# The product of u and the B row is written over the B row in PSUM, the scan reads it there, and other VectorE work of a step is put ahead of the product

## The chip, the cores and the metric

The kernel runs on one core of a Trainium2 chip. The metric is the device time of one execution in microseconds (us); lower is better. The kernel before was timed three times: 453.12, 454.28 and 461.84 us, median 454.28 us.

## The reference, cut to what matters

The input holds four images of 1024 tokens by 64 features. Each image goes through three blocks: a linear-attention token mixer (scores `q k^T`, multiplied element by element with a fixed 1024 x 1024 matrix, times the values, a projection and a PReLU), a state-space block with a residual and a layer norm, and a two-layer mixture of experts with a residual and a layer norm. The change lies in the recurrence of the state-space block:

```
delta = softplus(x_conv @ W_dt + b_dt)          # per token, 128 channels
u     = delta * x_conv
for n in range(16):                              # states
    decay_n = exp(delta * A[:, n])
    h_n[t]  = decay_n[t] * h_n[t-1] + u[t] * B_n[t]
    y      += h_n * C_n                          # C_n, B_n: one number per token
```

Channels lie on the 128 partitions, tokens along the free dimension. B_n is one row of 1024 numbers that every channel needs.

## The kernel before, in words

All synchronisation is written by hand: each engine has one list of instructions in program order and waits on named semaphores. The work is laid out in phases p = -1 to 5 of 16 steps each. Phase p scans image p (step n handles state n; k = 16p + n counts the scans, 64 in all), runs the head of image p + 1 (the token mixer, the projections, delta and u) and the tail of image p - 1 and, in its last steps, of p - 2 (output projection, layer norms, experts). So a step holds pieces of three images on each engine.

One scan step k on each engine:

- TensorE (PE), `states_in(k)` (line 383): two matmuls with a selector matrix spread row n of B over all partitions into `b_row`, a PSUM tile of 128 x 1024 that exists once. In step k PE issues `states_in(k + 1)` first (line 547), before anything else of that step. Before the change it waits there until the product k has been formed (`ub_ready`, line 391).
- VectorE (DVE), `drive(k)` (line 831): `ub = u * b_row`, one tensor_tensor of 128 x 1024 into one of two SBUF buffers `ub`. Then `scan_step(k)` (line 841): one tensor_tensor_scan over `decay` and `ub` into `h`, one of three buffers.
- ScalarE (ACT), `decay_of` (line 585): `decay` for k + 1, two buffers, free again when scan k - 1 is done.
- GpSimd (POOL), `weigh(k)` (line 739): `hc = h * c_row` once scan k is done; SP's queue brings `c_row` (C spread over the partitions) four steps ahead.
- PE, `states_out(k - 2)` (line 397): eight transposes of `hc` that add up in the PSUM tile `acc_y`.

The rest of PE's list in a step, always behind `states_in(k + 1)`: early tail work, `states_out(k - 2)`, the head's `head_part` (line 428; the matmuls into `acc_r` that use the `mixed` tile of the step before), late tail work (`last_part`, line 489), and last `scores(head, n)` (line 443), which fills both halves of the PSUM tile `work` with the scores that VectorE multiplies in the NEXT step. In steps 9 to 13 the place of the scores is taken by the convolution, gate, B/C and dt products.

VectorE's list in a step before the change: `drive(k)`; head pieces of steps 12, 13 and 15 (`states`, `step_sizes`, the sum for delta); the early tail pieces and `head_part` (line 849: two tensor_tensors `mixed = gam * work` in each of the steps 1 to 8, which wait for PE's scores); `scan_step(k)`; late tail pieces; PReLU in step 9; u in step 15. In the last scanning phase (p = 3) there is no head and the early tail pieces come behind the scan.

Of the kernel before, what the change touches and what calls it, by code (L numbers as in the profile page):

```python
# [18 lines left out]
ALU = mybir.AluOpType  # L19
# [3 lines left out]
P = 128  # L23
IMAGES = 4
T = 1024
# [70 lines left out]
def vit_layer(nc, xT, gammaT, packed, routed_w, route, out):  # L96
    with ExitStack() as ctx:
        def sb(name, shape, dt=F32):
            return ctx.enter_context(nc.sbuf_tensor(name, shape, dt))

        def ps(name, shape):
            return ctx.enter_context(nc.psum_tensor(name, shape, F32))

        def sem(name):
            return ctx.enter_context(nc.semaphore(name))
# [31 lines left out]
        delta = sb("delta", [P, 2, T])  # L137
        u = sb("u", [P, 2, T])
        decay = sb("decay", [P, 2, T])
        ub = sb("ub", [P, 2, T])  # L140
        h = sb("h", [P, 3, T])
        c_row = sb("c_row", [P, 4, T])
        hc = sb("hc", [P, 2, T])
# [12 lines left out]
        b_row = ps("b_row", [P, T])  # L156
# [57 lines left out]
        ub_ready = sem("ub_ready")  # L214
        scan_done = sem("scan_done")
# [22 lines left out]
        def step_of(p, n):  # L238

            head = p + 1 if p + 1 < IMAGES else None  # L240
            scan = p if 0 <= p < IMAGES else None
            return head, scan, last_steps(p, n), STEPS * p + n

        def work_use(image, use):
            return WORK_USES * image + use
# [30 lines left out]
        def tail_to_read(image, n, half_step):  # L276

            return tail_to_fill(image, n, EARLY) if half_step == LATE else tail_to_fill(image, n - 1, LATE)
# [65 lines left out]
        def _(pe):  # L344
# [38 lines left out]
            def states_in(k):  # L383

                b, n = k // STEPS, k % STEPS
                if n == 0:
                    pe.wait_ge(bc_split, b + 1)
                    if b == 0:
                        pe.wait_ge(s_sel, 1)
                if k:  # L390
                    pe.wait_ge(ub_ready, k)
                for i in range(2):
                    mm = nc.tensor.matmul(b_row[:, i * HALF:(i + 1) * HALF], sel[:, n, :],  # L393
                                          bc3[:, b % 2, i * HALF:(i + 1) * HALF], start=True, stop=True)
                mm.then_inc(b_ready, 1)
# [147 lines left out]
            for p in PHASES:  # L543
                for n in range(STEPS):
                    head, scan, last, k = step_of(p, n)
# [236 lines left out]
        def _(dve):  # L782
# [48 lines left out]
            def drive(k):  # L831

                b, n = k // STEPS, k % STEPS
                if n == 0:
                    dve.wait_ge(u_ready, b + 1)
                dve.wait_ge(b_ready, k + 1)
                if k >= 2:
                    dve.wait_ge(scan_done, k - 1)
                nc.vector.tensor_tensor(ub[:, k % 2, :], u[:, b % 2, :], b_row[:, :], ALU.mult).then_inc(ub_ready, 1)  # L839

            def scan_step(k):
                dve.wait_ge(ub_ready, k + 1)
                dve.wait_ge(decay_ready, k + 1)
                if k >= 3:
                    dve.wait_ge(hc_ready, k - 2)
                nc.vector.tensor_tensor_scan(h[:, k % 3, :], decay[:, k % 2, :], ub[:, k % 2, :], 0.0,  # L846
                                             ALU.mult, ALU.add).then_inc(scan_done, 1)

            def head_part(b, n):
# [81 lines left out]
            def last_part(b, n, half_step):  # L931
                use = tail_to_read(b, n, half_step)
                bank = None if use is None else tail_at(b, use)[0]
                if use in (USE_YT, USE_YT + 1):
                    at = slice((use - USE_YT) * HALF, (use - USE_YT + 1) * HALF)
                    dve.wait_ge(*tail_filled(b, use))
                    dve.wait_ge(work_read, work_use(b, USE_GATE) + 2)
                    nc.vector.tensor_tensor(yg[:, at], gate[:, b % 2, at], bank[:, :], ALU.mult)\
                        .then_inc(tail_taken(b, use)[0], 1)
                if use == USE_OUT1:  # L940

                    dve.wait_ge(*tail_filled(b, use))
                    nc.vector.scalar_tensor_tensor(out=yg[:, 0:HALF], in0=bank[:, :], scalar=const("b_out"),
                                                   in1=hT[:, b % 2, :], op0=ALU.add, op1=ALU.add)\
                        .then_inc(tail_taken(b, use)[0], 1)
                if use == USE_X1:
                    dve.wait_ge(*tail_filled(b, use))
                    norm(2 * b, 0, None, rows(bank[:, :]))
                if use in (USE_L1, USE_L1 + 1):
                    i = use - USE_L1  # L950
                    dve.wait_ge(*tail_filled(b, use))
                    for g in range(8 * i, 8 * i + 8):
                        at = GROUPS_IMG * b + g
                        op = nc.vector.tensor_scalar(f[:, g * GROUP:(g + 1) * GROUP],  # L954
                                                     bank[:, (g % 8) * GROUP:(g % 8 + 1) * GROUP],
                                                     group_b[:, 0, at:at + 1], 0.0, ALU.add, ALU.max)
                    op.then_inc(tail_taken(b, use)[0], 1)
                if use == USE_OUT2:
                    dve.wait_ge(*tail_filled(b, use))
                    dve.wait_ge(h1b_ready, b + 1)  # L960
                    nc.vector.tensor_tensor(ln_x[:, :], bank[:, :], h1b[:, :], ALU.add)\
                        .then_inc(tail_taken(b, use)[0], 1)
                    dve.wait_ge(*tail_taken(b, use))
                    norm(2 * b + 1, 0, None, rows(ln_x[:, :]))
                if (n, half_step) == (ln_at(b)[0] + 1, LATE):
                    norm(2 * b, 1, None)
                if (n, half_step) == (ln_at(b)[0] + 3, EARLY):
                    if b:
                        dve.wait_ge(h1b_ready, b)
                    norm(2 * b, 2, rows(h1[:, :]))  # L970
                if (n, half_step) == (ln_at(b)[1] + 1, LATE):
                    norm(2 * b + 1, 1, None)
                if (n, half_step) == (ln_at(b)[1] + 3, EARLY):
                    norm(2 * b + 1, 2, rows(res[:, :]))

            for p in PHASES:
                for n in range(STEPS):
                    head, scan, last, k = step_of(p, n)
                    if scan is not None:
                        drive(k)  # L980
                    if head is not None and n == 12:
                        states(head)
                    if head is not None and n == 13:
                        step_sizes(head)
                    if head == 0 and n == 13:

                        dve.wait_ge(bc_hi, 1)
                        nc.vector.tensor_tensor(qT[:, :], bc, bc3[:, 0, :], ALU.subtract).then_inc(bc_rest, 1)
                        dve.wait_ge(bc_mid, 1)
                        nc.vector.tensor_tensor(qT[:, :], qT[:, :], bc3[:, 0, :], ALU.subtract).then_inc(bc_rest2, 1)  # L990
                    if head is not None and n == 15:

                        dve.wait_ge(sp_step, 2 * head + 2)
                        nc.vector.tensor_tensor(delta[:, head % 2, :], delta[:, head % 2, :], sp_pos[:, :], ALU.add)\  # L994
                            .then_inc(delta_ready, 1)
                    if head is not None:
                        for b, m in last:
                            last_part(b, m, EARLY)
                        head_part(head, n)
                    if scan is not None:  # L1000
                        scan_step(k)
                    if head is None:
                        for b, m in last:
                            last_part(b, m, EARLY)
                    for b, m in last:
                        last_part(b, m, LATE)
                    if head is not None and n == 9:
                        prelu(head)
                    if head is not None and n == 15:

                        dve.wait_ge(delta_ready, head + 1)
                        nc.vector.tensor_tensor(u[:, head % 2, :], delta[:, head % 2, :], xc, ALU.mult)\
                            .then_inc(u_ready, 1)
                    if p == -1 and n == 1:
                        routes()
                    if p == -1 and n == 13:
                        group_bias()
# [65 lines left out]
```

## Time and profile before

| | |
|---|---|
| median of three runs | 454.28 us |
| the profiled execution | 453.12 us |
| its span (first to last instruction) | 451.3 us |
| VectorE busy | 392.6 us (87%), 391 instructions |
| TensorE matmul busy | 343.3 us (76%), 1499 instructions |
| GpSimd busy | 198.8 us (44%), 86 instructions |
| ScalarE busy | 161.0 us (36%), 234 instructions |
| mean granted TensorE clock | 0.859 of full speed |

The span is that of the instructions that the trace holds; the execution's own time lies 1.8 us above it. A line number is a line of the kernel before. "Busy" of an engine is a sum over its instructions; idle time of an engine counts only where some other engine then waits for it. The granted clock is a share of 2.4 GHz, and the engine runs at that or at 1.2 GHz. `ub`, `b_row`, `h`, `mixed`, `work`, `acc_y`, `acc_r` and `hc` in the rows are the tiles named above; some names in rows are shared by tiles that overlap in use.

### The profile page before, as it was taken

How to read it: one execution, taken by the hardware profiler on the slowest of the kernel's cores; microseconds unless marked ns; L12 is line 12 of the kernel's file. 1: busy time of each engine (PE TensorE's matmuls, PEld its weight loads, DVE VectorE, ACT ScalarE, POOL GpSimd, SP SyncE). 2: the span in 40 equal slices, each digit the busy share in tenths (PEclk: the TensorE clock that was granted, in tenths of full speed). 3: DMA queues.
4: the chain of work that ended last, by engine and by line, in shares of the span. 5: the costliest groups of instructions: out<-in, count | busy, mean ns of one | idle time of the engine just before them, and what ended most of it. 6: DMA issues, size and time to landing. Idle time of an engine off the chain costs nothing.

```text
span 451.3 us, 4528 instructions
## 1 busy us (share of the span) xinstructions
PE 343.3 (76%) x1499; PEld 204.7 (45%) x1520; DVE 392.6 (87%) x391; ACT 161.0 (36%) x234; POOL 198.8 (44%) x86
## 2 busy tenths in 40 slices
PE   8999679978477896786998776796694544966782
PEld 5423334434254442444874333356582233666572
DVE  3443799999998999999999999989999999998523
ACT  1202832226643322267272222376342222333032
POOL 7070044544784544357353333487444444544000
PEclk9999979989976999898699898898566685789596
DMA  8900513243224444232234343222144362212311
GB/s 297 384 1 23 192 46 136 98 131 122 100 87 132 149 149 141 93 116 99 94 126 138 100 151 116 94 97 80 63 158 130 108 185 96 93 49 70 93 49 23
DMA packets 33063, 52.02 MB, mean 115 GB/s; under 512 B 6608, under 2 KB 22992, under 8 KB 32784
## 3 DMA queue, kind: packets, MB, share of 16 engines
q1 hardware_dynamic: 32720, 50.60, 33.3%
q10 hardware_dynamic: 320, 1.13, 0.9%
q8 instruction: 12, 0.20, 0.2%
q14 instruction: 11, 0.09, 0.1%
HBM read 42.03 MB, written 1.31 MB: 96 GB/s over the span
## 4 chain that ended last, share of the span: by engine, by line
DVE 48%; PE 24%; issue 23%; ACT 3%; DMA 0%; DVEq 0%; SPq 0%
DVE h L846 15%; DVE ub L839 13%; PE work L450 5%; DVE mixed L866 4%; PE work L458 4%; PE work L380 3%; PE tail L529 2%; PE acc_y L404 2%; PE acc_r L438 2%; DVE f L954 2%; PE b_row L393 1%; DVE ln_s L923 1%; DVE delta L994 1%; DVE pre L873 1%; DVE hT L878 1%
## 5 line engine op out<-in xcount | busy, mean ns | idle before, releaser
L745 POOL TENSOR_TENSOR hc<-h,c_row 128x1024 f32<-128x1024 f32 x64 | 158.5, 2478 | 194.6 <-DVE h L846 162.3
L846 DVE TENSOR_TENSOR_SCAN h<-decay,ub 128x1024 f32<-128x1024 f32 x64 | 174.9, 2733 | 0.9
L594 ACT ACTIVATE decay<-delta,neg_a 128x1024 f32<-128x1024 f32 x64 | 73.2, 1147 | 164.2 <-DVE h L846 146.1
L393 PE MATMUL b_row<-bc,sel 128*128 128x512 bf16 x107 | 40.3, 446 | 68.0 <-DVE ub L839 65.2
L404 PE MATMUL acc_y<-pack,hc 128*128 128x128 f32 x512 | 81.3, 312 | 1.5 <-POOL hc L745 1.5
L404 PEld LDWEIGHTS acc_y<-pack,hc 128*128 128x128 f32 x512 | 73.2, 164 | 19.7 <-issue 8.9
L839 DVE TENSOR_TENSOR ub<-u,b_row 128x1024 f32<-128x1024 f32 x64 | 76.7, 1198 | 0.4 <-PE b_row L393 0.3
L450 PE MATMUL work<-qT,x_in 128*128 128x512 f32 x128 | 65.6, 637 | 0.0
L866 DVE TENSOR_TENSOR mixed<-gam,work 128x512 f32<-128x512 f32 x64 | 41.8, 680 | 17.2 <-PE work L450 17.2
L393 PEld LDWEIGHTS b_row<-bc,sel 128*128 128x128 bf16 x128 | 9.4, 104 | 102.9 <-DVE ub L839 90.9
L450 PEld LDWEIGHTS work<-qT,x_in 128*128 128x128 f32 x128 | 22.9, 199 | 33.1 <-issue 24.4
L438 PE MATMUL acc_r<-mixed,v_sb 128*64 128x512 f32 x128 | 36.9, 659 | 0.0
L529 PE MATMUL tail<-f,group_w 128*128 128x64 f32 x192 | 28.4, 313 | 1.7 <-DVE f L954 1.4
L529 PEld LDWEIGHTS tail<-f,group_w 128*128 128x128 f32 x192 | 27.9, 231 | 2.4 <-DVE f L954 1.8
L659 ACT ACTIVATE ln_q<-ln_x 128x512 f32<-128x512 f32 x8 | 5.0, 630 | 34.4 <-DVE ln_x L908 34.4
L600 ACT ACTIVATE mixed<-work,b_mc 128x512 f32<-128x512 f32 x8 | 5.5, 687 | 30.4 <-PE work L458 30.3
L380 PE MATMUL work<-mixed,pack 128*128 128x512 f32 x32 | 15.6, 611 | 0.1
L458 PE MATMUL work<-hT,w_mc 128*128 128x512 f32 x16 | 8.7, 671 | 8.0 <-DVE hT L878 8.0
L734 POOL TENSOR_TENSOR expert_w<-expert_w 128x2048 f32<-128x2048 f32 x2 | 9.0, 4524 | 12.5 <-DMA expert_w<-routed_w 12.5
L380 PE MATMUL work<-x_in,wqk 128*128 128x512 f32 x16 | 12.2, 906 | 0.7 <-DVE wvo L792 0.5
L887 DVE TENSOR_SCALAR mixed<-work,pack 128x512 f32<-128x512 f32 x8 | 6.0, 747 | 7.4 <-PE work L380 7.0
L763 POOL TENSOR_TENSOR h1b<-h,pack 128x512 f32<-128x512 f32 x4 | 5.2, 1312 | 15.3 <-DVE h L929 15.3
(118 smaller groups left out, 368.7 us busy)
## 6 DMA issues: line engine op xcount, KB each, us to landing
c_row<-c_dram SPq DMA_DIRECT2D x64, 512.0 KB, 3.7
group_w<-expert_w SPq DMA_DIRECT2D x64, 128.0 KB, 2.5
gam<-gammaT SPq DMA_DIRECT2D x8, 512.0 KB, 9.5
expert_w<-routed_w SPq DMA_DIRECT2D x1, 2048.0 KB, 16.6
x_in<-xT SPq DMA_DIRECT2D x4, 256.0 KB, 4.9
out<-ln_q SPq DMA_DIRECT2D x8, 128.0 KB, 2.0
pack<-packed ACTq DMA_DIRECT2D x1, 740.0 KB, 6.7
pack<-packed ACTq DMA_DIRECT2D x1, 362.0 KB, 3.7
```

Source lines behind the costliest of these rows:

```text
L380: nc.tensor.matmul(work[:, i * HALF:(i + 1) * HALF], weights, moving[:, i * HALF:(i + 1) * HALF], start=True, stop=True).then_inc(work_ful ...
L393: mm = nc.tensor.matmul(b_row[:, i * HALF:(i + 1) * HALF], sel[:, n, :], bc3[:, b % 2, i * HALF:(i + 1) * HALF], start=True, stop=True)
L404: mm = nc.tensor.matmul(acc_y[:, c * P:(c + 1) * P], hc[:, k % 2, c * P:(c + 1) * P], ident, start=(n == 0 and c % 4 == 0), stop=(n == STA ...
L438: mm = nc.tensor.matmul(acc_r[D * i:D * i + D, :], v_sb[:, j, :], mixed[:, j % 2, i * HALF:(i + 1) * HALF], start=(j == 0), stop=(j == TIL ...
L450: nc.tensor.matmul(work[:, i * HALF:(i + 1) * HALF], x_in[:, j * P:(j + 1) * P], qT[:, i * HALF:(i + 1) * HALF], start=True, stop=True).th ...
L458: nc.tensor.matmul(work[:, i * HALF:(i + 1) * HALF], weights(i), hT[:, b % 2, :], start=True, stop=True).then_inc(work_full, 1)
L529: mm = nc.tensor.matmul(bank[:, (g % 8) * GROUP:(g % 8 + 1) * GROUP], group_w[:, g, layer, :], f[:, g * GROUP:(g + 1) * GROUP], start=True ...
L594: nc.scalar.activation(decay[:, k % 2, :], delta[:, b % 2, :], ACT.Exp, scale=neg_a[:, n:n + 1])\
L745: nc.gpsimd.tensor_tensor(hc[:, k % 2, :], h[:, k % 3, :], c_row[:, k % 4, :], ALU.mult)\
L839: nc.vector.tensor_tensor(ub[:, k % 2, :], u[:, b % 2, :], b_row[:, :], ALU.mult).then_inc(ub_ready, 1)
L846: nc.vector.tensor_tensor_scan(h[:, k % 3, :], decay[:, k % 2, :], ub[:, k % 2, :], 0.0, ALU.mult, ALU.add).then_inc(scan_done, 1)
L866: nc.vector.tensor_tensor(mixed[:, j % 2, at], gam[:, j, at], work[:, at], ALU.mult)\
```

## The change

The SBUF tile `ub` is gone. `drive(k)` writes `u * b_row` over `b_row` itself, and the scan reads its second input from there. Since `b_row` is then in use until the scan is done, PE's `states_in(k + 1)` waits for scan k instead of product k. `drive(k)` no longer waits for scan k - 2. In VectorE's list `drive(k)` moves from the start of the step to just before `scan_step(k)`, behind the head pieces and the early tail pieces; in phase 3 the early tail pieces come ahead of product and scan instead of behind them.

```diff
-        ub = sb("ub", [P, 2, T])
...
                 if k:
-                    pe.wait_ge(ub_ready, k)
+                    pe.wait_ge(scan_done, k)
...
                 dve.wait_ge(b_ready, k + 1)
-                if k >= 2:
-                    dve.wait_ge(scan_done, k - 1)
-                nc.vector.tensor_tensor(ub[:, k % 2, :], u[:, b % 2, :], b_row[:, :], ALU.mult).then_inc(ub_ready, 1)
+                nc.vector.tensor_tensor(b_row[:, :], u[:, b % 2, :], b_row[:, :], ALU.mult).then_inc(ub_ready, 1)
...
-                nc.vector.tensor_tensor_scan(h[:, k % 3, :], decay[:, k % 2, :], ub[:, k % 2, :], 0.0,
+                nc.vector.tensor_tensor_scan(h[:, k % 3, :], decay[:, k % 2, :], b_row[:, :], 0.0,
                                              ALU.mult, ALU.add).then_inc(scan_done, 1)
...
                     head, scan, last, k = step_of(p, n)
-                    if scan is not None:
-                        drive(k)
                     if head is not None and n == 12:
                         states(head)
...
                         head_part(head, n)
-                    if scan is not None:
-                        scan_step(k)
                     if head is None:
                         for b, m in last:
                             last_part(b, m, EARLY)
+                    if scan is not None:
+                        drive(k)
+                        scan_step(k)
                     for b, m in last:
                         last_part(b, m, LATE)
```

## Rows read from the trace of the kernel before

**Rows 1.** The page's chain that ended last, shares of the span by engine.
```profile
DVE 48%; PE 24%; issue 23%; ACT 3%; DMA 0%; DVEq 0%; SPq 0%
```

**Rows 2.** Groups by line, VectorE: names, shapes, count | busy us, mean ns | idle before.
```profile
L846 DVE TENSOR_TENSOR_SCAN h<-decay,ub 128x1024 f32<-128x1024 f32 x64 | 174.9, 2733 | 0.9
```

**Rows 3.** The waits of VectorE and TensorE: who waited for whom: us, times, longest.
```profile
DVE mixed L866 <- PE work L450: 17.2, 18, 6.2
...
PE b_row L393 <- DVE ub L839: 65.2, 38, 5.3
```

**Rows 4.** Timeline, one plain head step of phase 0: start us, duration us, instruction, count.
```profile
87.52 1.19 DVE L839 TENSOR_TENSOR ub<-u,b_row 128x1024 f32<-128x1024 f32 x1
...
88.76 0.11 PEld L393 LDWEIGHTS b_row<-bc,sel 128*128 128x128 bf16 x2 [1.02 <-DVE ub L839]
...
89.21 1.04 PE L404 MATMUL acc_y<-pack,hc 128*128 128x128 f32 x8
...
90.17 1.08 PE L438 MATMUL acc_r<-mixed,v_sb 128*64 128x512 f32 x4
...
91.18 1.98 PE L450 MATMUL work<-qT,x_in 128*128 128x512 f32 x4
```

**Rows 5.** Timeline where VectorE waited for the scores, at 231 us.
```profile
231.22 1.94 PE L450 MATMUL work<-qT,x_in 128*128 128x512 f32 x4
...
232.34 0.69 DVE L866 TENSOR_TENSOR mixed<-gam,work 128x512 f32<-128x512 f32 x1
...
233.19 0.69 DVE L866 TENSOR_TENSOR mixed<-gam,work 128x512 f32<-128x512 f32 x1 [0.17 <-PE work L450]
...
233.80 2.28 DVE L846 TENSOR_TENSOR_SCAN h<-decay,ub 128x1024 f32<-128x1024 f32 x1
```

**Rows 6.** Timeline of VectorE: the first product and scan, and the last scan.
```profile
55.94 1.22 DVE L839 TENSOR_TENSOR ub<-u,b_row 128x1024 f32<-128x1024 f32 x1
57.20 2.29 DVE L846 TENSOR_TENSOR_SCAN h<-decay,ub 128x1024 f32<-128x1024 f32 x1
...
408.47 3.44 DVE L846 TENSOR_TENSOR_SCAN h<-decay,ub 128x1024 f32<-128x1024 f32 x1
```

**Rows 7.** Timeline of TensorE: two of the late tail products.
```profile
154.88 0.66 PE L506 MATMUL tail<-pack,y_t 128*128 128x128 f32 x4
...
208.19 1.90 PE L529 MATMUL tail<-f,group_w 128*128 128x64 f32 x16
```

**Rows 8.** Groups by line, VectorE: work that reads PE's other products.
```profile
L954 DVE TENSOR_SCALAR f<-tail,group_b 128x64 f32<-128x64 f32 x48 | 9.7, 271 | 0.6 <-PE tail L529 0.6
L887 DVE TENSOR_SCALAR mixed<-work,pack 128x512 f32<-128x512 f32 x8 | 6.0, 747 | 7.4 <-PE work L380 7.0
...
L873 DVE TENSOR_SCALAR pre<-acc_r,pack 128x512 f32<-128x512 f32 x8 | 5.6, 740 | 1.4 <-PE acc_r L438 1.4
```

**Rows 9.** Two lines' own views: duration ns min/median/max, first and last start, form.
```profile
L839 DVE TENSOR_TENSOR ub<-u,b_row x64: 1186/1194/1222, 55.9 to 407.2; 128x1024 f32<-128x1024 f32 x64
...
L1012 DVE TENSOR_TENSOR u<-delta,mixed x4: 1192/1194/1225, 54.7 to 323.1; 128x1024 f32<-128x1024 f32 x4
```

**Rows 10.** Timeline: a GpSimd product and the scan that starts during it.
```profile
96.88 2.36 POOL L745 TENSOR_TENSOR hc<-h,c_row 128x1024 f32<-128x1024 f32 x1 [2.23 <-DVE h L846]
97.95 3.44 DVE L846 TENSOR_TENSOR_SCAN h<-decay,ub 128x1024 f32<-128x1024 f32 x1
```

**Rows 11.** Timeline: TensorE after an idle stretch, at 137 us.
```profile
137.73 1.03 PE L393 MATMUL b_row<-bc,sel 128*128 128x512 bf16 x2 [4.25 <-DVE ub L839]
...
140.27 3.47 PE L450 MATMUL work<-qT,x_in 128*128 128x512 f32 x4
```

**Rows 12.** Stretches: length, busy us of PE, PEld, DVE, ACT, POOL, granted clock, DMA share, GB/s.
```profile
330.00:384.00 54.00, 28.52 (x128) 20.47 (x129) 53.34 (x38) 14.87 (x24) 22.25 (x10) 0.66 0.42 129
412.00:451.00 39.00, 24.04 (x138) 18.81 (x136) 17.58 (x45) 9.45 (x29) 3.42 (x2) 0.78 0.20 54
```

**Rows 13.** Timeline of ScalarE: its pass over a 128 x 1024 PSUM tile.
```profile
334.25 1.02 ACT L650 ACTIVATE y_t<-acc_y 128x1024 f32<-128x1024 f32 x1 [0.81 <-PE acc_y L404]
```

## The prediction

> **What bounds the kernel now.** I read the chain that ended last first, then VectorE's groups and waits, then the timeline. VectorE leads the chain [rows 1]. Its wait for PE's scores comes to only 17.2 us, most of it before the first scan, while PE waits 65.2 us for the product u * B before it may refill `b_row` [rows 3]. So during the scans VectorE works almost without a gap and PE follows one step behind. The timeline shows how. In a plain head step the product starts at 87.52 and ends at 88.71; PE is released at 88.76, refills `b_row`, transposes `hc`, does the `acc_r` matmuls and starts the scores at 91.18 [rows 4]. These scores are for the next step, and VectorE meanwhile has `mixed`, the scan and the next product to do. PE's string of work, some 4.4 us, is hidden under VectorE's 4.6 us per step.
>
> **The change, part by part.** *PE's release.* `states_in(k + 1)` heads PE's list in step k. Its wait moves from the end of product k to the end of scan k, and everything queued behind it moves too: transposes, `acc_r`, tail products, scores. Who waits for that: in the next step VectorE's two `mixed`, which now stand ahead of the product, need those scores. The order becomes a closed ring: scan k, PE's string, `mixed`, product, scan k + 1. What hid PE's string (the scan and the product) is now before and after it. SP's and GpSimd's queues keep their order and gain slack, and the `decay` for the next scan is released by the scan before, so neither is on the ring.
>
> *The ring, in numbers.* Release to first score is 91.18 - 88.71 = 2.47 us [rows 4]. Scores start to start of the second `mixed` is 233.19 - 231.22 = 1.97, and from there to the next VectorE instruction 0.61 [rows 5]. The gap from scan end to product is 2.47 + 1.97 + 0.61 = 5.0 us in a plain head step. Product to scan, start to start, is 1.26, rounded to 1.25 [rows 6], and an undisturbed scan takes 2.28 [rows 5]. The new period is 8.6 us against 4.6.
>
> *All gaps.* There are 64 scans and 63 gaps between them. With PE at full clock I estimate, from these rows:
> - 24 gaps before steps 1 to 8 of three phases. Ten plain ones of 5.0 make 50. Eight with a tail product on PE, 0.66 for the small ones [rows 7] and about 0.95 for the output projection, 5.55 to 5.9 each, make 45.6. The two in phase 1 before steps 1 and 2 have no `acc_r`, 4.05 each, and the two in phase 0 have no transposes either, 3.2 each: 14.5. The two that open phase 2 carry a group layer and the second output product (1.90 each [rows 7]) and VectorE's reading of the latter: 12.1. Sum 122.2.
> - 24 gaps of steps 8 to 15 and the turn of a phase: where only the row refill is in the way, 0.7; PReLU behind `acc_r`, 4.6 (1.5 for the two passes of L873, 0.7 for the next); the B/C halves 4.2 to 5.5 and the dt halves 3.3 (L887, L896) behind their matmuls [rows 8]; group layers 5.1 (0.65 + 1.04 + 1.90 on PE, then eight pieces at 0.2 us [rows 7, 8], L954); u 1.2 [rows 9]. Sum 17 in phase 0, 27.8 in phases 1 and 2: 72.6.
> - 15 gaps in phase 3, where tail pieces now stand ahead of the product and wait for PE's string of the same step: from 0.7 (refill alone) to 6.2. Sum 40.3.
>
> Together 235.1 us, of which 177.6 are PE's string and 57.5 VectorE's own work behind it.
>
> *Product in place.* The trace holds no VectorE instruction that writes PSUM. The bounds: 1.02 us, what another engine's quickest pass over a 128 x 1024 PSUM tile takes [rows 13], or 0.17 x 64 = 11 us less; and the scan's pace, 2.28, if reading and writing one bank must take turns, or 1.08 x 64 = 69 us more. I take 1.19, since the same operation with its output in SBUF is the nearest row, and an input from PSUM costs it nothing: 1194 ns against 1194 for two SBUF inputs [rows 9].
>
> *Scan from PSUM.* By that comparison the source costs nothing, and I take 2.28. The Trainium skill, "VectorE: DVE Perf Modes", in its section on the TRN2 errata, charges a PSUM source 62 cycles more than an SBUF source; by its 0.96 GHz that would be 0.065 us a scan and 4 us in all, an estimate from that page, which rows 9 do not bear out.
>
> *Scans that GpSimd holds up.* The scan that starts at 97.95 during `hc` ends at 101.39, which is 2.15 after `hc` ends at 99.24, as if it had started only then [rows 10]; the product, with one input in PSUM, never exceeds 1.222 [rows 9]. All scans take 174.9 us [rows 2], against 64 x 2.28 = 145.9: 29 us are such hold-ups, which I count as gone. They lie in steps without `mixed`. Should the hold-up stay, it is small: the new scan starts at least 0.7 + 1.25 = 1.95 after the one before, when `hc` has only 0.4 left.
>
> *The sum.* Until the first product 55.9 [rows 6]; 64 x (1.25 + 2.28) = 225.9; gaps 235.1; from the end of the last scan, at 411.9, to the end of the span at 451.3, 39.4 [rows 6], plus about 1 for the last tail products, which also start later. That is 557.3 of span and, with the 1.8 that this execution's time (453.12) lies above its span, 559. The profiled execution is the fastest of the three and 1.2 below the median.
>
> *The clock.* PE now idles 0.61 + 1.25 + 2.28 = 4.1 us in each ring. After 4.25 us idle the rows show the refill at 1.03 and the scores at 3.47 us against 1.94 [rows 11, 5]: the lower of the two levels, 1.2 instead of 2.4 GHz. The stretches to compare: 53% PE busy (28.52 of 54) had a granted clock of 0.66, and 62% (24.04 of 39) had 0.78 [rows 12]. The ring's PE share would be about 6 in 10, so I take 0.72: PE's 177.6 us become 177.6 / 0.72 = 247, 69 more. **Forecast: 559 + 69 = 628 us.**
>
> **The rivals.**
> - *A. The ring closes but the clock stays up.* 559 us. For it: the bursts are longer than those of the stretch at 0.66. Against: idle stretches of 4 us, in every step.
> - *B. The clock stays down throughout.* PE's string takes 3.47 / 1.94 = 1.8 times as long, 0.8 x 177.6 = 142 more: 701 us. Against: in the stretches of rows 12 it comes back part of the time.
> - *C. The product in place runs at the scan's pace.* 628 + 69 = 697 us. Nothing in the trace shows it or excludes it.
> - *D. Faster.* PE's other work does not wait, and what stays is the end of the hold-ups: 453 - 29, plus some 15 steps with nothing but a 0.7 refill to wait for, about 11 us: 435 us. This needs the scores of the next step in `work` before the scan ends. It decides on whether PE issues them ahead of `states_in(k + 1)`; PE's list has them behind, and one wait at its head holds the whole list. The Trainium skill, "SBUF — State Buffer", section "Who interferes with whom", says that a VectorE instruction with two SBUF inputs contends with a GpSimd instruction that reads SBUF and one with at most one does not; rows 10 agree, but that gain is already in the forecast.
> - *E. The change does less than it says:* the ring opens because VectorE has enough work of its own after a scan. Plain head steps have none, so at most the steps with layer-norm pieces (about 2.4 us) stay as they are, which is in the sum.
>
> **How the numbers follow.** The forecast, with the clock between its levels, has 0.62; A 0.16; B 0.11; C 0.05; D with any other way of staying level 0.05; the rest, 0.01, lies beyond B. The range takes in A at its lower end and nearly all of B and C: 560 to 697. A change of 2% either way, 9 us, is about what a measurement of this kernel can tell. Slower by more than that 0.95, within it 0.02, faster 0.03.
>
> **What would show it.** In the profile after: VectorE's idle time ahead of `mixed` rises from 17.2 us to well over 70, put down to PE's scores; scan to scan in plain head steps is 8.6 to 12 us instead of 4.6; PE's `b_row` matmuls wait for the scan and no longer for the product; no scan exceeds some 2.7 us; the product stays at 1.2; the mean granted clock falls from 0.859 towards 0.7. I would be wrong if the scores were in place when a scan ends (D), if product or scan change their length (C), or if the clock holds (A).

## The result and the profile after

The changed kernel takes 623.15 us (median of 12 runs) against 456.47 us for the kernel before (12 runs). The ratio is 1.368, with a 95% interval of 1.365 to 1.372: 167 us slower. The forecast was 628. The profiled execution took 623.5 us, its span is 621.7 us and its mean granted clock 0.778, against 0.859 before. Executions of one kernel fall into a faster and a slower group; the ratios here and below compare the faster ones alone, while the medians are over all, so a ratio is not quite the quotient of two medians. In the rows below, line numbers of the changed kernel are 1 to 3 lower than before.

First the profile's chain that ended last, shares by engine, beside [rows 1]:

```profile
PE 51%; DVE 40%; issue 7%; ACT 2%; DVEq 0%
```

TensorE (PE) has taken the lead. Then VectorE's groups by line (us busy, mean ns | idle before), beside [rows 2, 9], and the two waits beside [rows 3]:

```profile
L843 DVE TENSOR_TENSOR_SCAN h<-decay,b_row 128x1024 f32<-128x1024 f32 x64 | 146.3, 2286 | 2.2
...
L836 DVE TENSOR_TENSOR b_row<-u,b_row 128x1024 f32<-128x1024 f32 x64 | 78.3, 1223 | 10.2 <-PE b_row L392 9.9
```
```profile
DVE mixed L863 <- PE work L449: 91.9, 57, 6.4
...
PE b_row L392 <- DVE h L843: 209.5, 60, 6.1
```

The scans got 28.6 us shorter in sum (174.9 to 146.3), so VectorE's own work shrank. What grew is its waiting: 91.9 us ahead of `mixed` instead of 17.2, and more ahead of the tail pieces. PE waits 209.5 us, now for the scan.

One plain head step of phase 0 (a step of 1 to 8 without tail work), as a timeline (start us, duration us, instruction, count), beside [rows 4]:

```profile
111.64 2.29 DVE L843 TENSOR_TENSOR_SCAN h<-decay,b_row 128x1024 f32<-128x1024 f32 x1
...
113.99 1.01 PE L392 MATMUL b_row<-bc,sel 128*128 128x512 bf16 x2 [4.24 <-DVE h L843]
...
114.79 1.91 PE L403 MATMUL acc_y<-pack,hc 128*128 128x128 f32 x8
...
116.63 1.47 PE L437 MATMUL acc_r<-mixed,v_sb 128*64 128x512 f32 x4
116.88 2.34 POOL L744 TENSOR_TENSOR hc<-h,c_row 128x1024 f32<-128x1024 f32 x1 [7.97 <-PE acc_y L403]
118.03 1.98 PE L449 MATMUL work<-qT,x_in 128*128 128x512 f32 x4
...
119.20 0.69 DVE L863 TENSOR_TENSOR mixed<-gam,work 128x512 f32<-128x512 f32 x1 [5.27 <-PE work L449]
...
120.06 0.69 DVE L863 TENSOR_TENSOR mixed<-gam,work 128x512 f32<-128x512 f32 x1 [0.17 <-PE work L449]
120.66 1.22 DVE L836 TENSOR_TENSOR b_row<-u,b_row 128x1024 f32<-128x1024 f32 x1
121.92 2.29 DVE L843 TENSOR_TENSOR_SCAN h<-decay,b_row 128x1024 f32<-128x1024 f32 x1
```

This is the closed ring: the scan ends at 113.93, PE starts its string at 113.99, the second `mixed` starts at 120.06, the product at 120.66, the next scan at 121.92. The period is 10.28 us where it was 4.6. The first half of PE's string runs at the lower clock (refill 1.01, transposes 1.91), the scores at the higher one (1.98).

### The profile page after: what moved, and what is told of

The parts are those of the page before. It is cut to its first block, busy times and chain, and to the rows that moved or that the text cites. A ratio compares the mean times of both kernels' runs of the same rounds, so it can differ in the third digit from the quotient of the medians.

```text
span 621.7 us, 4469 instructions
## 1 busy us (share of the span) xinstructions
PE 387.6 (62%) x1499; PEld 228.9 (37%) x1520; DVE 355.2 (57%) x391; ACT 161.0 (26%) x234; POOL 184.9 (30%) x86
## 4 chain that ended last, share of the span: by engine, by line
PE 51%; DVE 40%; issue 7%; ACT 2%; DVEq 0%
DVE h L843 21%; DVE b_row L836 12%; PE acc_y L403 10%; PE work L449 10%; PE b_row L392 7%; PE acc_r L437 7%; PE tail L528 4%; PE work L379 3%; PE b_row L347 2%; PE work L528 1%; DVE f L951 1%; ACT f L680 1%; PE tail L536 1%; PE tail L509 1%; DVE pre L870 1%
## 5 line engine op out<-in xcount | busy, mean ns | idle before, releaser
L744 POOL TENSOR_TENSOR hc<-h,c_row 128x1024 f32<-128x1024 f32 x64 | 150.2, 2348 | 374.1 <-PE acc_y L403 343.3
L392 PE MATMUL b_row<-bc,sel 128*128 128x512 bf16 x107 | 47.8, 522 | 211.5 <-DVE h L843 209.5
L843 DVE TENSOR_TENSOR_SCAN h<-decay,b_row 128x1024 f32<-128x1024 f32 x64 | 146.3, 2286 | 2.2
L403 PE MATMUL acc_y<-pack,hc 128*128 128x128 f32 x512 | 102.6, 368 | 0.0
L403 PEld LDWEIGHTS acc_y<-pack,hc 128*128 128x128 f32 x512 | 92.1, 197 | 24.7 <-issue 19.9
L863 DVE TENSOR_TENSOR mixed<-gam,work 128x512 f32<-128x512 f32 x64 | 43.7, 687 | 91.9 <-PE work L449 91.9
L836 DVE TENSOR_TENSOR b_row<-u,b_row 128x1024 f32<-128x1024 f32 x64 | 78.3, 1223 | 10.2 <-PE b_row L392 9.9
L437 PE MATMUL acc_r<-mixed,v_sb 128*64 128x512 f32 x128 | 48.6, 850 | 0.0
L951 DVE TENSOR_SCALAR f<-tail,group_b 128x64 f32<-128x64 f32 x48 | 9.8, 276 | 22.3 <-PE tail L528 22.3
L680 ACT ACTIVATE f<-tail,group_b 128x64 f32<-128x64 f32 x48 | 10.5, 329 | 11.7 <-PE tail L528 11.7
L437 PEld LDWEIGHTS acc_r<-mixed,v_sb 128*64 128x64 f32 x128 | 8.4, 183 | 13.6 <-issue 8.4
## 6 DMA issues: line engine op xcount, KB each, us to landing
expert_w<-routed_w SPq DMA_DIRECT2D x1, 2048.0 KB, 16.7
```

The lines of the kernel that those rows point to most:

```text
L403: mm = nc.tensor.matmul(acc_y[:, c * P:(c + 1) * P], hc[:, k % 2, c * P:(c + 1) * P], ident, start=(n == 0 and c % 4 == 0), stop=(n == STA ...
L437: mm = nc.tensor.matmul(acc_r[D * i:D * i + D, :], v_sb[:, j, :], mixed[:, j % 2, i * HALF:(i + 1) * HALF], start=(j == 0), stop=(j == TIL ...
L680: op = nc.scalar.activation(f[:, g * GROUP:(g + 1) * GROUP], bank[:, (g % 8) * GROUP:(g % 8 + 1) * GROUP], ACT.Relu, bias=group_b[:, layer ...
L744: nc.gpsimd.tensor_tensor(hc[:, k % 2, :], h[:, k % 3, :], c_row[:, k % 4, :], ALU.mult)\
L836: nc.vector.tensor_tensor(b_row[:, :], u[:, b % 2, :], b_row[:, :], ALU.mult).then_inc(ub_ready, 1)
L863: nc.vector.tensor_tensor(mixed[:, j % 2, at], gam[:, j, at], work[:, at], ALU.mult)\
```

## The experiments

The theory was that TensorE's release at the end of the scan, with its whole list queued behind that one wait, costs the time, and that the lower clock makes it dearer. The rivals were VectorE's new order by itself, a cost of reading and writing PSUM in place, and a string that is long whatever the clock.

**VectorE's order alone.** The changed order, but the product goes to `ub` in SBUF and PE is released at the product's end, as before:

```diff
-                    pe.wait_ge(scan_done, k)
+                    pe.wait_ge(ub_ready, k)
...
-nc.vector.tensor_tensor(b_row[:, :], u[:, b % 2, :], b_row[:, :], ALU.mult)
+nc.vector.tensor_tensor(ub[:, k % 2, :], u[:, b % 2, :], b_row[:, :], ALU.mult)
```

> Only VectorE's order is changed: product and scan stand together behind the step's other work, but the product goes to the SBUF tile ub as before and TensorE is released at the product's end. Theory (the release of TensorE is what costs): from product end to the second mixed 4.4 us, 0.6 to the next product, 1.2 for it, so 6.25 us a plain head step against 4.6 before and 10.3 after, the scan hidden under TensorE's string; some 500 us in all (485 to 525), so most of the 167 us is gone. Rival (VectorE's order alone is the loss, because mixed waits for scores at the head of the step): 590 us or more. Scans that start during a GpSimd product are held up again (sum of scans above 160 us).

Measured: 492.99 us; ratio to before 1.082 (1.045 to 1.120). In the timeline:

```profile
75.34 2.29 DVE L846 TENSOR_TENSOR_SCAN h<-decay,ub 128x1024 f32<-128x1024 f32 x1
75.37 0.60 PE L393 MATMUL b_row<-bc,sel 128*128 128x512 bf16 x2 [1.92 <-DVE ub L839]
...
79.81 0.69 DVE L866 TENSOR_TENSOR mixed<-gam,work 128x512 f32<-128x512 f32 x1 [0.17 <-PE work L450]
80.41 1.21 DVE L839 TENSOR_TENSOR ub<-u,b_row 128x1024 f32<-128x1024 f32 x1
81.66 2.29 DVE L846 TENSOR_TENSOR_SCAN h<-decay,ub 128x1024 f32<-128x1024 f32 x1
```

PE now refills while the scan runs, and the period is 6.32 (6.25 expected). So the order explains some 36 of the 167 us: the product, at the end of the step, still releases PE late. The rest needs the wait for the scan.

**In place alone.** The product overwrites `b_row` and PE waits for the scan, but VectorE's order is that of before:

```diff
                     head, scan, last, k = step_of(p, n)
+                    if scan is not None:
+                        drive(k)
...
                         head_part(head, n)
+                    if scan is not None:
+                        scan_step(k)
...
-                    if scan is not None:
-                        drive(k)
-                        scan_step(k)
```

> The product overwrites b_row and the scan reads it there, TensorE waits for the scan, but VectorE keeps its old order (product first in the step). Theory: the ring is scan, TensorE's string, mixed, scan, with the product inside the string's time: one product (1.25 us) shorter than after in each of the 24 head steps, 8.8 to 9 us a plain one, and less waiting in the last scanning phase; 550 us (530 to 580). Rival (order is the loss): near 455.

Measured: 541.27 us; ratio 1.190 (1.158 to 1.222). Its plain head steps lasted 7.4 us where the clock was up and 9.0 to 10.2 where it was not. One of the short ones:

```profile
77.71 2.28 DVE L843 TENSOR_TENSOR_SCAN h<-decay,b_row 128x1024 f32<-128x1024 f32 x1
...
80.05 0.61 PE L392 MATMUL b_row<-bc,sel 128*128 128x512 bf16 x2 [2.98 <-DVE h L843]
...
80.69 1.23 DVE L836 TENSOR_TENSOR b_row<-u,b_row 128x1024 f32<-128x1024 f32 x1 [0.70 <-PE b_row L392]
...
84.49 0.69 DVE L863 TENSOR_TENSOR mixed<-gam,work 128x512 f32<-128x512 f32 x1 [0.17 <-PE work L449]
85.10 2.28 DVE L843 TENSOR_TENSOR_SCAN h<-decay,b_row 128x1024 f32<-128x1024 f32 x1
```

The product lies inside PE's string here, so the ring is shorter by one product. The wait, with the product in place, costs 84 us, and this is net of the scans, which sum to 146.1 us as in the changed kernel instead of 174.9. The order alone costs 36; together they cost 167, more than the sum of 120, because only together do scan, string, `mixed` and product stand end to end. The wait without the product in place was not run in the old order.

**The PSUM operands.** Order and wait as after the change, but the product goes to `ub` in SBUF and the scan reads it there:

```diff
-nc.vector.tensor_tensor(b_row[:, :], u[:, b % 2, :], b_row[:, :], ALU.mult)
+nc.vector.tensor_tensor(ub[:, k % 2, :], u[:, b % 2, :], b_row[:, :], ALU.mult)
...
-nc.vector.tensor_tensor_scan(h[:, k % 3, :], decay[:, k % 2, :], b_row[:, :], 0.0,
+nc.vector.tensor_tensor_scan(h[:, k % 3, :], decay[:, k % 2, :], ub[:, k % 2, :], 0.0,
```

> As after, order and wait (TensorE waits for the scan), but the product goes to ub in SBUF and the scan reads it from SBUF. Theory (PSUM operands cost nothing, the wait does all): 615 to 632 us, plain head step 10.2. Rival (writing and reading PSUM in place costs): clearly under 610. If scans are held up by GpSimd they exceed 2.4 us in steps where GpSimd's product starts first.

Measured: 648.23 us; ratio 1.435 (1.397 to 1.473). That is 25 us more than after the change, outside what was expected. PSUM in place does not cost; it saves. The scans sum to 15.7 us more than in the changed kernel:

```profile
L846 DVE TENSOR_TENSOR_SCAN h<-decay,ub 128x1024 f32<-128x1024 f32 x64 | 162.0, 2531 | 2.2
```

The same place in both kernels shows how. With the product in SBUF:

```profile
148.55 2.35 POOL L745 TENSOR_TENSOR hc<-h,c_row 128x1024 f32<-128x1024 f32 x1 [5.71 <-PE acc_y L404]
148.79 4.25 DVE L846 TENSOR_TENSOR_SCAN h<-decay,ub 128x1024 f32<-128x1024 f32 x1
```

And in the changed kernel:

```profile
149.11 2.34 POOL L744 TENSOR_TENSOR hc<-h,c_row 128x1024 f32<-128x1024 f32 x1 [5.89 <-PE acc_y L403]
149.37 2.29 DVE L843 TENSOR_TENSOR_SCAN h<-decay,b_row 128x1024 f32<-128x1024 f32 x1
```

A quarter of a microsecond into GpSimd's product, the scan with two SBUF inputs lasts 4.25 us and the one with an input in PSUM 2.29. In the changed kernel 16 scans start while a product of GpSimd runs, with up to 2.3 us of it left, and every scan takes 2.29. The Trainium skill, "SBUF — State Buffer", section "Who interferes with whom", says that a VectorE instruction with two SBUF inputs contends with a GpSimd instruction that reads SBUF, and that one with at most one does not; these rows bear it out.

Not all of the 25 us is the placement. The two profiles differ by 23.1 us of span. From the first product to the end of the last scan it is 16.7 (544.9 against 528.2). Another 6.9 lie behind the last scan (48.4 against 41.5), where PE's granted clock was 0.69 instead of 0.81, and 0.4 less lies ahead of the first product. Two kernels with the product in PSUM have as long an end, the one with only the product in place (47.9, at 0.65) and the one with the refill in the middle (46.8, at 0.68), so nothing ties that part to the placement.

**The clock.** As after the change, with six extra matmuls into `work` while PE would only wait. `work` is free from the second `mixed` to the next scores, and the results are overwritten unused:

```diff
+                    if head is not None and 0 <= k and 1 <= n <= 7:
+                        pe.wait_ge(work_read, work_use(head, USE_S + 2 * n))
+                        warm_up(work, gam[:, 0, 0:2 * INNER], 6)
                     if 0 <= k + 1 < STEPS * IMAGES:
                         states_in(k + 1)
```

> As after, with six extra matmuls (results unused, into the free tile work) in the head steps 1 to 7 of the scanning phases while TensorE would wait for the scan. Theory (part of the ring is the lower clock): granted clock in the head steps near 1.0, plain head step 8.6 us instead of 10.3, some 21 steps x 1.7 = 36 us less, 587 us (575 to 600). Rival (the string is as long at full clock): no change, 623, or slower if the extra matmuls outlast the scan.

Measured: 582.96 us; ratio to before 1.294 (1.269 to 1.318), 40 us less than after the change.

```profile
86.20 2.29 DVE L846 TENSOR_TENSOR_SCAN h<-decay,b_row 128x1024 f32<-128x1024 f32 x1
...
88.55 0.60 PE L392 MATMUL b_row<-bc,sel 128*128 128x512 bf16 x2 [0.61 <-DVE h L846]
88.99 1.04 PE L403 MATMUL acc_y<-pack,hc 128*128 128x128 f32 x8
...
92.98 0.69 DVE L866 TENSOR_TENSOR mixed<-gam,work 128x512 f32<-128x512 f32 x1 [0.17 <-PE work L449]
93.59 1.22 DVE L839 TENSOR_TENSOR b_row<-u,b_row 128x1024 f32<-128x1024 f32 x1
...
94.85 2.29 DVE L846 TENSOR_TENSOR_SCAN h<-decay,b_row 128x1024 f32<-128x1024 f32 x1
```

The ring is the same, but refill and transposes take 0.60 and 1.04 us and the period is 8.65, the 8.6 of the prediction's sum at full clock. Work that produces nothing made the kernel 40 us faster: for these 21 head steps the clock's cost is shown. In the other steps no run kept the clock up.

**The refill last.** As after the change, but PE's refill, with its wait for the scan, stands behind the step's transposes, `acc_r`, tail products and scores:

```diff
-                    if 0 <= k + 1 < STEPS * IMAGES:
-                        states_in(k + 1)
                     for b, m in last:
                         last_part(b, m, EARLY)
...
                         scores(head, n)
+                    if 0 <= k + 1 < STEPS * IMAGES:
+                        states_in(k + 1)
+                    if head is not None:
                         head_late(head, n)
```

> As after, but in TensorE's list the refill of the B row for the next step, with its wait for the scan, stands behind the step's transposes, tail products and scores instead of ahead of them. Theory (what costs is the work queued behind the wait): the scores are ready when a scan ends, the refill (0.7 us) hides under the two mixed, plain head step 4.8 us (scan 2.28, mixed 1.2, product 1.25); scans undisturbed at 2.29. Against before: 29 us of hold-ups less, some 11 us of bare refills more: 437 us (428 to 450), faster than before. Rival (one PSUM buffer for row, product and scan is the loss): 500 or more.

Measured: 444.76 us (13 runs) against 457.54 of before in the same comparison; ratio 0.982 (0.977 to 0.987). It is 29% faster than the changed kernel. The 1.8% by which it beats the kernel before is clear of no change by its interval, but less than the 2% that the prediction took for what a measurement can tell, and the 437 us expected were not reached.

```profile
82.70 2.29 DVE L844 TENSOR_TENSOR_SCAN h<-decay,b_row 128x1024 f32<-128x1024 f32 x1
82.83 1.98 PE L449 MATMUL work<-qT,x_in 128*128 128x512 f32 x4
84.91 1.26 DVE L864 TENSOR_TENSOR mixed<-gam,work 128x512 f32<-128x512 f32 x2
...
85.05 0.61 PE L392 MATMUL b_row<-bc,sel 128*128 128x512 bf16 x2 [0.23 <-DVE h L844]
...
86.08 1.22 DVE L837 TENSOR_TENSOR b_row<-u,b_row 128x1024 f32<-128x1024 f32 x1
87.34 2.29 DVE L844 TENSOR_TENSOR_SCAN h<-decay,b_row 128x1024 f32<-128x1024 f32 x1
```

The scores are made during the scan, the refill hides under `mixed`, and the period is 4.64. One PSUM tile for row, product and scan is no loss. The wait is the same; what stood behind it was the loss.

**The refill last, with the product in SBUF.** The kernel above with the edit of the PSUM experiment, and PE released by the product. 

> As the kernel with the refill last, but the product goes to ub in SBUF, the scan reads it there, and the refill waits for the product only. Theory (a scan with one input in PSUM isn't held up by GpSimd's product, one with two SBUF inputs is): scans sum to 165 to 175 us instead of 146, 450 to 465 us, that is 13 to 28 us above the kernel with the product in PSUM, although it never waits for a refill. Rival (PSUM placement does nothing): the same or a little faster, since the refill is never bare.

Measured: 462.66 us; ratio to before 1.019 (0.996 to 1.043), 18 us more than with the product in PSUM. The scans, here first with SBUF, then with PSUM:

```profile
L847 DVE TENSOR_TENSOR_SCAN h<-decay,ub 128x1024 f32<-128x1024 f32 x64 | 169.2, 2644 | 2.2
```
```profile
L844 DVE TENSOR_TENSOR_SCAN h<-decay,b_row 128x1024 f32<-128x1024 f32 x64 | 146.3, 2286 | 2.2
```

The scans take 22.9 us more, and 5.0 are given back by shorter waits for a refill (6.1 us instead of 11.1). Again not all of the 18 is the placement. The profiled executions are 14.5 us apart: 12.4 more from the first product to the end of the last scan (364.0 against 351.6), 5.0 less ahead of it, and 7.1 more behind it (46.5 against 39.4), with PE at a granted clock of 0.60 there instead of 0.81.

**The refill in the middle.** Behind transposes and `acc_r`, ahead of late tail products and scores:

```diff
                         head_part(head, n)
+                    if 0 <= k + 1 < STEPS * IMAGES:
+                        states_in(k + 1)
                     for b, m in last:
                         last_part(b, m, LATE)
```

> As after, but the refill with its wait stands behind the transposes and the acc_r matmuls and still ahead of late tail products and scores. Theory (the ring is as long as what stands behind the wait): refill 0.65 and scores 1.97 stay in the ring, so a plain head step is 0.65 + 1.97 + 0.61 + 1.25 + 2.28 = 6.75 us if the clock stays up, against 10.3 after and 4.8 with the refill last; 530 us (505 to 555). Rival (the wait as such costs, wherever it stands): above 600 or, if only its first place matters, like the kernel with the refill last.

Measured: 531.49 us; ratio 1.176 (1.149 to 1.204). In a step with the clock up:

```profile
91.53 2.29 DVE L843 TENSOR_TENSOR_SCAN h<-decay,b_row 128x1024 f32<-128x1024 f32 x1
...
93.87 0.61 PE L392 MATMUL b_row<-bc,sel 128*128 128x512 bf16 x2 [2.36 <-DVE h L843]
...
94.31 1.88 PE L449 MATMUL work<-qT,x_in 128*128 128x512 f32 x4
...
98.09 2.29 DVE L843 TENSOR_TENSOR_SCAN h<-decay,b_row 128x1024 f32<-128x1024 f32 x1
```

The period is 6.56 us, between 4.64 with the refill last and 8.65 with everything behind it, all at full clock. The ring is as long as what stands behind the wait.

## Why the prediction was right, and where it was not

*The ring.* It predicted a plain head step of 8.6 us at full clock and named the string refill, transposes, `acc_r`, scores. The kernel with the clock kept up shows 8.65, and the two other places of the refill show that each piece counts as forecast.

*The clock.* 0.72 put the gap between scan end and product at 4.44 / 0.72 + 0.61 = 6.8 us; it is 6.7 (120.66 - 113.93). All 63 gaps, each taken as the product's start less the scan's start and 2.28, sum to 301.8 us against 235.1 + 69 = 304. By groups they are 169.3 before steps 1 to 8, 82.5 in steps 8 to 15 and 50.0 in phase 3, over the full-clock estimates by 47, 10 and 10. So the total hit, but the 0.72 did not spread evenly: the head steps paid more, and that the 10 and 10 are the clock is not shown.

That 0.72 fitted is luck. The prediction read it as a mean granted clock off PE's busy share, and both steps of that failed. PE is 57% busy in a stretch of head steps and 56% in one of phase 3, yet the granted clocks are 0.81 and 0.62:

```profile
70.00:132.00 62.00, 35.63 (x106) 17.00 (x108) 29.01 (x25) 6.89 (x6) 14.07 (x6) 0.81 0.14 50
475.00:580.00 105.00, 59.23 (x290) 46.84 (x294) 67.01 (x67) 26.62 (x52) 38.60 (x17) 0.62 0.28 90
```

(Stretch, length, busy PE, PEld, DVE, ACT, POOL, granted clock, DMA share, GB/s.) And the mean is no measure of the string: at 0.81 PE's part of a plain gap takes as long as at 4.44 / (6.73 - 0.61) = 0.73. In the ring shown above the granted clock is 1.00 while PE idles (111.64 to 113.93), 0.52 from 113.93 to 116.60, 0.87 from there to 120.00, and 1.00 again after it. The lower level falls on the work, the higher one is spent on idle time. By these figures the clock costs the ring 2.67 x 0.48 + 3.40 x 0.13 = 1.7 us, an estimate; with the clock kept up it is 1.63 us shorter. Rivals A and B fall with the same gap, which would be 5.0 us by A and 4.44 x 1.8 + 0.61 = 8.6 by B. The prediction's sign "towards 0.7" was too low: 0.778.

*The product in place.* Taken at 1.19, measured at 1.223: 0.03 x 64 = 2 us, most of which the new place in the order brings, as the product into SBUF takes 1.215 there. Neither bound (1.02, 2.28) was near; rival C is excluded.

*The scan from PSUM.* Taken at 2.28, measured at 2.286. The 0.065 us that the prediction worked out from the Trainium skill, "VectorE: DVE Perf Modes", for a PSUM source are not there.

*The ends.* The first product starts at 52.0 us instead of 55.9; nothing ahead of it differs between the kernels, and the seven experiments have it at 51.6 to 57.8, so this is scatter. From the end of the last scan it is 41.5 us against 40.4. Sum: 52.0 + 64 x 3.537 (226.4) + 301.8 + 41.5 = 621.7, forecast 626. Two slips in the prediction's working are too small to matter: 5.0 + 0.66 is 5.66 and not 5.55, and 2.28 - 1.19 is 1.09 and not 1.08.

*Besides the reading of the clock, a step failed* in the part on the scans that GpSimd holds up: "Should the hold-up stay, it is small", with `hc` left for only 0.4 us when the next scan starts. It rested on another sentence, that GpSimd's queue keeps its order and gains slack. It does not: `hc` needs a buffer that the transposes of `states_out` free, and those stand behind the moved wait too. So `hc` starts 2.95 us after the scan's end (116.88), not at once, and in the short steps it falls right on the next scan. It cost nothing only because the scan reads PSUM; with `ub` in SBUF the scans took 15.7 us more in sum. The forecast had the outcome right and these two sentences wrong.

*Rival D*, the faster one, named its own condition: the scores issued ahead of the wait. Meeting it gave 444.76 where D said 435. The profiled execution, at 450.53, shows where D is short. The first product, at 57.8 instead of 55.9, and the end, at 39.4 as before, make 2 us. The waits for the refill, 11.1 us, are what D had put down. But from the first product to the end of the last scan D's terms leave 356.0 - 29 + 11 = 338 us, and it is 351.6. Of these 13.6 us, VectorE's longer waits for the B/C products (4.7 us instead of 1.8) and for a group layer (3.7 instead of none) make 6.6; where the rest comes from stays open.

## What to carry to other kernels

When a wait is moved later on an in-order engine, price everything behind it in that engine's list, not the instruction that carries it. Here the same wait cost 167 us at the head of the list and nothing at its end. If a buffer must be reused after its reader, issue the refill last in the step, so that the next step's inputs are made before the engine stops. And a VectorE operand kept in PSUM can pay where GpSimd works at the same time: from the first product to the end of the last scan it saved 17 and 12 us in two pairs of kernels here.

## What the runs showed that was not expected

- The hold-up works both ways. In the kernel with order and wait changed and `ub` in SBUF, the scan that started first held up GpSimd: two products took 6.17 us instead of 4.7, and all of them 170.1 us instead of the 150.2 of the changed kernel.

```profile
136.08 2.29 DVE L846 TENSOR_TENSOR_SCAN h<-decay,ub 128x1024 f32<-128x1024 f32 x1
136.66 6.17 POOL L745 TENSOR_TENSOR hc<-h,c_row 128x1024 f32<-128x1024 f32 x2 [7.90 <-PE acc_y L404]
```

- Matmuls that nobody reads, placed in a wait of 4.2 us, raised the mean granted clock from 0.778 to 0.848 and shortened the ring by 1.6 us; 40 us in all.
- VectorE's product that reads and writes the same PSUM tile takes 1.223 us for 128 x 1024 elements. With the output in SBUF it is 1.198 in the kernel before and 1.215 at the same place in the order, so writing in place itself adds 0.008.
